# An attention block inside a transformer layer: the context product with stationary probabilities in halves of 16 bits instead of stationary fp32 values

**Trace summary.** One profiled execution on the slowest core, in us unless ns is written; L12 is line 12 of the kernel. 1 busy time (PEld: TensorE's weight loads), 2 busy tenths in 40 slices (PEclk: granted clock), 3 DMA queues, 4 the chain that ended last, 5 costly groups with the idle time before them and its releaser, 6 DMA issues.

```text
span 3176.2 us, 44712 instructions
## 1 busy us (share of the span) xinstructions
PE 3003.0 (95%) x15376; PEld 1566.1 (49%) x15376; DVE 1969.1 (62%) x3474; ACT 993.8 (31%) x1782; POOL 772.0 (24%) x1193
## 2 busy tenths in 40 slices
PE   3799999999999769999999999999999999999999
PEld 3456666566566534444444444444444444444444
DVE  7666776776666556656555656655655665665565
ACT  3465656656555511111111111111111111111112
POOL 3254544444444211201111111110210210120110
PEclk8899999999999979999999999999999999999999
DMA  3333323232323220010010010010010010000002
GB/s 132 100 95 85 105 82 107 80 106 74 107 85 96 87 100 0 0 41 0 0 41 1 0 40 1 0 40 2 0 40 1 0 40 1 0 6 35 0 0 93
DMA packets 93150, 144.68 MB, mean 46 GB/s; under 512 B 6352, under 2 KB 54480, under 8 KB 92880
## 3 DMA queue, kind: packets, MB, share of 16 engines
q1 hardware_dynamic: 93008, 142.64, 14.6%
HBM read 100.67 MB, written 41.94 MB: 45 GB/s over the span
## 4 chain that ended last, share of the span: by engine, by line
PE 63%; issue 0%; DVE 0%; DVEq 0%; ACT 0%; ACTq 0%
PE bank L76 21%; PE bank L77 21%; PE bank L78 21%; DVE x_all L1307 0%; PE bank L1183 0%; DVEq L1090 0%; ACT yT L1210 0%; DVE acc L1233 0%; DVEq L1302 0%; DVEq L1307 0%; ACT silu_t L1195 0%; ACTq L1200 0%; DVEq L1304 0%; ACT L1193 0%; ACTq L1210 0%
## 5 line engine op out<-in xcount | busy, mean ns | idle before, releaser
L1220 DVE SCALAR_TENSOR_TENSOR mid<-bank,mid_scale,silu_t 128x512 f32<-128x512 f32 x512 | 384.1, 750 | 781.2 <-PE bank L78 781.2
L1191 ACT ACTIVATE silu_t<-bank,g_unscale 128x512 f32<-128x512 f32 x512 | 352.6, 689 | 1644.9 <-PE bank L78 1644.9
L743 DVE TENSOR_REDUCE row_max<-bank 128x1 f32<-128x128 f32 (+3 forms) x512 | 227.7, 485 | 300.9 <-PE bank L628 298.8
L76 PE MATMUL bank<-hT_hi,w_even 128*128 (+1 forms) x1024 | 390.2, 381 | 14.9 <-ACT silu_t L1195 8.3
L1225 DVE TENSOR_TENSOR mid_lo<-mid,mid_hi 128x512 f16<-128x512 f32 x512 | 384.1, 750 | 17.6
L77 PE MATMUL bank<-hT_lo,w_even 128*128 (+1 forms) x1024 | 390.2, 381 | 0.0
L78 PE MATMUL bank<-hT_hi,w_even 128*128 (+1 forms) x1024 | 390.1, 381 | 0.0
L76 PE MATMUL bank<-hT_hi,w_odd 128*128 (+1 forms) x1024 | 388.1, 379 | 0.0
L77 PE MATMUL bank<-hT_lo,w_odd 128*128 (+1 forms) x1024 | 388.1, 379 | 0.0
L78 PE MATMUL bank<-hT_hi,w_odd 128*128 (+1 forms) x1024 | 388.1, 379 | 0.0
L657 PE MATMUL bank<-p,v 128*128 128x512 f32 (+3 forms) x1024 | 310.8, 447 | 12.9 <-POOL p L1016 12.9
(11 more groups left out here) (175 smaller groups left out, 4726.6 us busy)
## 6 DMA issues: line engine op xcount, KB each, us to landing
rows<-qk_split SPq DMA_DIRECT2D x64, 512.0 KB, 3.0
w_even<-rows SPq DMA_DIRECT2D x128, 256.0 KB, 4.4
w_even<-rows SPq DMA_DIRECT2D x128, 128.0 KB, 2.6
w_f<-wg SPq DMA_DIRECT2D x10, 1024.0 KB, 5.0
w_f<-wu SPq DMA_DIRECT2D x10, 1024.0 KB, 7.1
w_f<-wd SPq DMA_DIRECT2D x10, 1024.0 KB, 9.6
x_all<-x SPq DMA_DIRECT2D x8, 512.0 KB, 9.0
x_t<-x SPq DMA_DIRECT2D x8, 512.0 KB, 5.9
```

The costliest lines, as they stand in the source:

```text
L76: nc.tensor.matmul(out, s[0], m[0], start=first, stop=False)
L743: nc.vector.tensor_reduce(row_max[:, h % 2, qt:qt + 1], bank[qt % 2][:, 0:(qt + 1) * P], AX.X, ALU.max).then_inc(max_done, 1)
L1191: nc.scalar.activation(silu_t[:, j % RING], g_bank[j % 2][:], ACT.Silu, scale=g_unscale[:, p:p + 1]).then_inc(silu_done, 1)
L1220: nc.vector.scalar_tensor_tensor(mid32[:, j % 2], u_bank[j % 2][:], mid_scale[:, p:p + 1], silu_t[:, j % RING], ALU.mult, ALU.mult).then_i ...
```

**Starting point.**

| | before |
|---|---|
| median of 3 runs | 3179.26 us (3177.77 to 3180.86) |
| the profiled execution's own time | 3177.96 us |
| its span in the trace | 3176.2 us |
| TensorE busy | 3003.0 us, 95% |
| VectorE busy | 1969.1 us, 62% |
| ScalarE busy | 993.8 us, 31% |
| GpSimd busy | 772.0 us, 24% |
| mean granted TensorE clock | 0.979 of full speed |

**Reference program.**

```python
q, k, v = split(h @ wqkv)                 # (8, 512, 16, 64) each
logits = einsum('bqhd,bkhd->bhqk', rope(q) / 8, rope(k))
probs = softmax(logits + causal)          # 512 x 512 per head
ctx = einsum('bhqk,bkhd->bqhd', probs, v) # the product that is turned round
x = x + ga * (ctx @ wo)
h = layernorm(x) * (1 + cb) + sb
x = x + gb * sum_e((silu(h @ wg[e]) * (h @ wu[e])) @ wd[e])
```

**Modification.** The probabilities become the stationary operand and the values the moving one, and both are split into fp16 halves. A head's context product becomes 30 fp16 products of 64 or 65 columns (ten blocks of 128 keys x 128 queries on or below the diagonal, three passes each; the 65th column holds ones). The result has the queries on the partitions, so that the row sums are a column per tile: VectorE takes a reciprocal of four elements per partition and multiplies, in place of a logarithm and an exponential on ScalarE. Since the output product wants the context's columns on the partitions, four fp32 transposes per pair of heads turn it back, into a bank that the maxima had used. The high halves of probabilities, values and context are written by ScalarE; the low half of the probabilities by VectorE for the six later blocks (768 columns) and by GpSimd for the four diagonal blocks (512 columns); those of values and context by VectorE. The diagonal blocks now lie side by side, so that one instruction of GpSimd masks all four. TensorE's order changes too: the context product of head h - 1 and the transposes stand behind the projection, at the end of head h, and the scaling of a context on VectorE comes one head later.

```diff
-            v32 = sb(st, "v32", [P, 2, TT * HG, P])
+            v_hi = sb(st, "v_hi", [P, 2, TT * HG, VW], F16)
+            v_lo = sb(st, "v_lo", [P, 2, TT * HG, D], F16)
             spare = sb(st, "spare", [P, 2, 2], F16)
             spare32 = sb(st, "spare32", [P, 2])
             row_max = sb(st, "row_max", [P, 2, TT])
             neg_max = sb(st, "neg_max", [P, 2, S], F16)
             p32 = sb(st, "p32", [P, 2, PW])
-            recip = sb(st, "recip", [P, S])
-            ctx32 = sb(st, "ctx32", [P, S])
+            p_hi = sb(st, "p_hi", [P, 2, PW], F16)
+            p_lo = sb(st, "p_lo", [P, 2, PW], F16)
+            inv_sum = sb(st, "inv_sum", [P, 2, TT, 1])
+            ctx_rows = sb(st, "ctx_rows", [P, TT, P])
             ctx_hi = sb(st, "ctx_hi", [P, 2, CC, S], F16)
             ctx_lo = sb(st, "ctx_lo", [P, 2, CC, S], F16)
...
                     def scores_qk(b, h, qt):
                         par, i = (h // HG) % 2, h % HG
+                        hh = H * b + h
                         if i == 0 and qt == 0:
                             pe.wait_ge(q_stacked, STACK * (G * b + h // HG + 1))
                             pe.wait_ge(k_stacked, STACK * (G * b + h // HG + 1))
-                        ready(pe, max_done, TT * (H * b + h) + qt - 1)
-                        nc.tensor.matmul(bank[qt % 2][:, 0:(qt + 1) * P], q_stack[:, par, i, 0, qt * P:(qt + 1) * P],
+                        if qt == 0:
+                            ready(pe, max_done, TT * hh)
+                        if qt == 2:
+                            ready(pe, ctx_split, CC * b + (h - 3) // 2)
+                        if qt == 3:
+                            pe.wait_ge(max_done, TT * hh + 2)
+                        to = row_scores(qt)
+                        nc.tensor.matmul(to, q_stack[:, par, i, 0, qt * P:(qt + 1) * P],
                                          k_stack[:, par, i, 0:(qt + 1) * P], start=True, stop=False)
-                        nc.tensor.matmul(bank[qt % 2][:, qt * P:(qt + 1) * P], ident_unit[:], max_mask[:],
+                        nc.tensor.matmul(to[:, qt * P:], ident_unit[:], max_mask[:],
                                          start=False, stop=True).then_inc(s_full, 1)
-                    def scores_kq(b, h, kt):
+                    def scores_kq(b, h):
                         par, i = (h // HG) % 2, h % HG
                         hh = H * b + h
-                        at = 2 * P if kt == 3 else 0
-                        to = bank[2 + min(kt, 2)][:, at:at + S - kt * P]
-                        rows = slice(kt * P, (kt + 1) * P)
-                        if kt < 3:
-                            ready(pe, exp_done, 3 * (hh - 1) + kt + 1)
-                        if kt == 0:
-                            pe.wait_ge(diag_done, hh + 1)
-                        nc.tensor.matmul(to, k_stack[:, par, i, rows], q_stack[:, par, i, 0, kt * P:], start=True, stop=False)
-                        nc.tensor.matmul(to, k_stack[:, par, i, rows], q_stack[:, par, i, 1, kt * P:], start=False, stop=False)
-                        last = nc.tensor.matmul(to, ones15[:], neg_max[:, h % 2, kt * P:], start=False, stop=True)
-                        if kt != 2:
-                            last.then_inc(st_full, 1)
+                        pe.wait_ge(diag_done, hh + 1)
+                        ready(pe, exp_done, 3 * (hh - 1) + 1)
+                        for kt in range(TT):
+                            rows = slice(kt * P, (kt + 1) * P)
+                            for part in range(2):
+                                nc.tensor.matmul(bank[2][:, rows], k_stack[:, par, i, rows], q_stack[:, par, i, part, rows],
+                                                 start=kt == 0 and part == 0, stop=False)
+                        nc.tensor.matmul(bank[2][:], ones15[:], neg_max[:, h % 2, :], start=False, stop=True).then_inc(st_full, 1)
+                        for kt in range(TT - 1):
+                            rows = slice(kt * P, (kt + 1) * P)
+                            later = slice((kt + 1) * P, S)
+                            to = bank[3][:, 0:3 * P] if kt == 0 else bank[4][:, ROFF[kt] - ROFF[1]:ROFF[kt] - ROFF[1] + (3 - kt) * P]
+                            if kt < 2:
+                                ready(pe, exp_done, 3 * (hh - 1) + 2 + kt)
+                            for part in range(2):
+                                nc.tensor.matmul(to, k_stack[:, par, i, rows], q_stack[:, par, i, part, later],
+                                                 start=part == 0, stop=False)
+                            last = nc.tensor.matmul(to, ones15[:], neg_max[:, h % 2, later], start=False, stop=True)
+                            if kt != 1:
+                                last.then_inc(st_full, 1)
                     def context(b, h):
                         par, i = (h // HG) % 2, h % HG
                         hh = H * b + h
-                        pe.wait_ge(mask_done, hh + 1)
+                        pe.wait_ge(p_hi_done, 2 * hh + 2)
+                        pe.wait_ge(p_lo_done, hh + 1)
+                        pe.wait_ge(p_later_done, hh + 1)
                         if i == 0:
                             pe.wait_ge(pair_free, values_turn(b, h // HG) + 1)
                         ready(pe, ctx_done, hh)
                         for kt in range(TT):
-                            last = nc.tensor.matmul(bank[5][:, kt * P:], v32[:, par, kt * HG + i, :],
-                                                    p32[:, h % 2, WOFF[kt]:WOFF[kt] + S - kt * P],
-                                                    start=kt == 0, stop=kt == TT - 1)
+                            vh, vl = v_hi[:, par, kt * HG + i, 0:D + 1], v_lo[:, par, kt * HG + i, :]
+                            for p_part, values, first in ((p_hi, vh, True), (p_hi, vl, False), (p_lo, vh, False)):
+                                for qt in range(kt, TT):
+                                    at = block_at(kt, qt)
+                                    last = nc.tensor.matmul(bank[5][:, qt * VW:qt * VW + values.shape[1]], p_part[:, h % 2, at:at + P],
+                                                            values, start=first and qt == 0,
+                                                           stop=kt == TT - 1 and p_part is p_lo)
                         last.then_inc(pv_full, 1)
+                    def context_columns(b, h, t):
+                        pe.wait_ge(ctx_done, H * b + h + 1)
+                        pe.wait_ge(max_done, t)
+                        for tt in range(TT):
+                            last = nc.tensor.transpose(bank[0][:, tt * P:(tt + 1) * P], ctx_rows[:, tt, :], ident32[:])
+                        last.then_inc(ct_full, 1)
...
                             if more:
                                 scores_qk(b, h + 1, 0)
                                 scores_qk(b, h + 1, 1)
-                            for kt in range(TT):
-                                scores_kq(b, h, kt)
-                            if not first or h >= 1:
-                                context(*before(b, h))
+                            scores_kq(b, h)
                             if more:
                                 scores_qk(b, h + 1, 2)
                                 scores_qk(b, h + 1, 3)
...
                                 output(b - 1, g, turn(b, h))
                             elif not first and g == 2:
                                 transposes(b - 1, turn(b, h))
+                            if not first or h >= 1:
+                                context(*earlier(b, h, 1))
+                            if h % 2 == 1 and (not first or h >= 3):
+                                context_columns(*earlier(b, h, 2), TT * (H * b + h + 1) + 3 if more else TT * H * B)
...
-                            dve.wait_ge(s_full, TT * hh + qt + 1)
-                            nc.vector.tensor_reduce(row_max[:, h % 2, qt:qt + 1], bank[qt % 2][:, 0:(qt + 1) * P], AX.X,
+                            dve.wait_ge(s_full, TT * hh + max(qt, 1) + 1)
+                            nc.vector.tensor_reduce(row_max[:, h % 2, qt:qt + 1], row_scores(qt), AX.X,
                                                     ALU.max).then_inc(max_done, 1)
...
-                    def values(b, n, t, banks=pair):
+                    def values_lo(b, n, t, banks=pair):
                         dve.wait_ge(pair_full, t + 1)
-                        ready(dve, pv_full, H * b + HG * (n - 1))
                         for half in range(2):
-                            for eo in range(2):
-                                last = nc.vector.tensor_scalar(value_part(v32, n % 2, half, eo), value_source(banks, half, eo),
-                                                               V_SHIFT, None, ALU.mult)
+                            dve.wait_ge(v_hi_done, 2 * (G * b + n) + half + 1)
```

(134 more changed lines are left out.)

**Estimate beforehand.** TensorE was taken to bound the attention stage, busy 149.6 of 160 us. From 3179 us, 83 us of TensorE saving came off and 28 us of new waits were added: 3124 us, range 3055 to 3185 us.

**Outcome.** Change in run time: +2.4%.

The changed kernel took 3258.29 us (median, 3257.42 to 3267.61) against 3180.06 us for the kernel before in the same comparison: a ratio of 1.0242, 95% interval 1.0229 to 1.0255, so 78 us slower. The profiled execution took 3257.42 us, its span 3255.7 us.

A forecast was written before the change was run, and what follows sets the result against it.

The forecast's parts named there:

- TensorE's saving: Attention stage: TensorE shorter by about 0.65 us per head, 83 us in all, between 15 and 145.
- the 30 short products: TensorE, context product: 30 fp16 products replace 2.21 us of fp32 per head, taking 1.25 us, between 0.84 and 1.65.
- The transposes: TensorE, context turned back: two 128-column transposes per head, at most 0.22 us each, taken as 0.3 us for both.
- The work of the other engines: Attention stage: VectorE about 6.2 us per head; ScalarE gains about 1.3 us, drops 1.2; GpSimd gains a 512-column subtraction.
- Its low half of 768 columns: VectorE, probabilities of the later blocks: the added low half takes 1.05 us per head.
- the charge for new waits: Attention stage: 0.2 us per head, some 28 us, with VectorE near the path where it rotates.
- The slower side: Attention stage: short products no faster than 128-column ones, longer chain delaying maxima and diagonals 0.5 us per head; 3220 us; slower 0.18.

**Why the prediction was wrong.**

**The main cause.** The change doesn't only turn the product round, it also moves it: from between the scores and the projection to behind the projection, with its scaling one head later and last in VectorE's list. That order alone costs 85 us: the old fp32 product in the new place took 3266.54 us against 3181.48 us. Put back, the changed kernel took 3179.35 us, 79 us less than the 3258.29 us measured for the change. Either comparison gives the whole 78 us. With the new order in both kernels the conversion takes 3266.54 to 3258.29 us, with the old order in both (and the rows of the context kept twice) 3181.48 to 3179.35 us: it is worth hardly anything in either (in the old order a ratio of 0.9987, 0.9977 to 0.9998, that is 1 to 7 us). The added work isn't free in the new order, since without VectorE's low half of the later blocks the changed kernel took 3196.66 us; but the 85 us come without any added work. The place of the product and the later scaling were moved together in these runs, and what each costs alone was not tried. Nor was the scaling put first in VectorE's list for a head, with the product left behind the projection.

**How the order costs.** In the kernel before, the rotation ran on VectorE beside the context product, which TensorE was at from 603.17 to 605.38 us:

```profile
601.26 0.22 PE L625 MATMUL bank<-w_even 128*128 128x128 f16 x1
...
602.56 0.68 DVE L750 TENSOR_TENSOR rot_part<-bank,cos_t 128x512 f32<-128x512 f32 x1
...
604.35 0.68 DVE L753 TENSOR_TENSOR rot_part<-bank,cos_t 128x512 f32<-128x512 f32 x1
```

At the old place the context product was what TensorE did while VectorE emptied the two banks that the next projection needs. Moved away, it leaves TensorE before the projection with nothing to do: 63 us of waits for the rotation between 100 and 1200 us of the changed kernel, and 21 us with the order put back. Then the moved product waits for the scaling that frees its only bank, and VectorE comes to the scaling last, after rotation, four maxima and the low half of the probabilities: 101 us more, and none among the listed waits with the order put back. The old fp32 product in the new place shows the same two waits, 38 and 53 us. And the next maxima wait for scores that TensorE makes only after the moved product. So two engines, one busy 80% and one 70% of a stretch of the attention stage, work in turns, and a head takes 8.5 us (640 us for 75 heads) instead of 7.8.

**TensorE's saving was there, and larger than forecast.** The prediction gave 1.25 us to the 30 short products, between 0.84 and 1.65; they took 0.90 us at the high clock. The transposes were put at 0.3 us per head; four for a pair of heads took 0.47 us there, 0.235 us per head. The saving is 2.21 - 0.90 - 0.235, about 1.08 us per head, an estimate of 138 us in all from single heads at the high clock, where 83 were forecast and 145 stood as the upper end. The Trainium skill, "TensorE: Matmul & The Clock Gate", section "Wait — 56ns, not 53.3ns?", gives about 25 ns as the least distance of two starts however short a product is; the trace agrees so far that 64 and 65 columns stay above it, at 30 ns with a new 128 x 128 weight load each. The Trainium skill, same page, section "Back-to-back issue gap", gives about 81 ns for a sustained stream of weight loads and products of 128 columns; here eight products of the scores with 128 columns each, every one with its own weight load, start within 0.44 us at the high clock, 55 ns each, and the measurement decides.

**The work of the other engines was about right.** VectorE was put at 6.2 us per head: 449.8 us busy for 75 heads are 6.0. Its low half of 768 columns took 1.26 us on average for 1.05 forecast (single ones between 0.96 and 1.52 us in the timelines). GpSimd's low half costs nothing in the new order: without it the changed kernel took 3258.99 us.

**The step that failed** is the charge for new waits, 0.2 us per head, put down as 28 us (on 128 heads it is 26). It was a guess from busy shares ("VectorE is near the path where it rotates") and priced the added work only. With 138 us saved on TensorE and the kernel 78 us slower, new waits and a lower clock took some 216 us. The new order accounts for about 79 of them. The places of the context product and of its scaling were in the diff, and the prediction never asked what TensorE had been doing while VectorE rotated, nor what stands between one context product and the next when they share one bank. The lines of before gave the answer: the rotation (four times 0.68 us) begins 1.3 us after TensorE's first scores for a head; TensorE then has its scores, and 2.21 us of context product that covered the rest of the rotation. The other 137 us or so were lost in the old order too, where hardly any of the saving arrived (3179.35 us). Two runs show parts of that, told next; where the rest goes stays open.

**The slower side had been priced by another way.** The prediction also named a way to 3220 us: short products as slow as 128-column ones, and a longer chain through ScalarE, GpSimd and VectorE that delays the maxima. The products were fast. Of the chain, GpSimd's low half cost nothing in the new order; its mask was not moved there. With the context product put back before the projection the chain does count: with GpSimd's mask also ahead of its sums of the rotation the kernel took 3138.99 us against 3182.86 us for the kernel before, about 39 us less by the ratios than with the product put back alone. Leaving out VectorE's low half instead gave 3133.57 us, about 44 us less. That second number holds some of the chain as well: VectorE's subtraction had made one of GpSimd's sums take 1.98 us instead of 1.27, and the mask stands behind the sums.

**The clock took a share.** TensorE's mean granted clock between 400 and 1040 us is 0.94 in the changed kernel and 0.98 in the kernel before; 0.5 would be the lower of its two levels, 1.2 GHz, throughout. In the stretch from 640 to 660 us TensorE was busy for only 11.45 of 20 us in the changed kernel, and its clock there is 0.74 on average:

```profile
640.00:660.00 20.00, 11.45 (x128) 8.94 (x125) 8.71 (x16) 10.18 (x21) 11.19 (x11) 0.74 0.48 134
```

The kernel before, at other heads by then but busy throughout, has there

```profile
640.00:660.00 20.00, 20.00 (x124) 12.90 (x122) 13.80 (x30) 11.35 (x24) 4.82 (x13) 1.00 0.22 64
```

The lower clock comes on top of the waits: 0.04 of some 1100 us is about 44 us, an upper estimate, since TensorE is idle in part of that time. Idle and busy time between 400 and 1040 us show both. TensorE's idle time went from 0.36 to 1.74 us per head (29.5 us for 82 heads, 130.7 us for 75). Its busy time fell from 7.45 to 6.79 us per head, by 0.65 us, where the products alone would give 1.08. The lower clock explains some of the 0.4 us between them; how much was not tried.

**What to carry to other kernels.**

Before pricing an operation that moves, ask what the engine did in its old place while another one was finishing something, and what it will do there now; a filler that is taken away costs the wait that it covered. Where two engines hand banks to each other and each has one fixed order, write the ring down, with what each must finish before the other can go on, and add it up: busy shares of 80% and 70% did not mean slack here. When a change does two things, as here a conversion and a new order, price each by itself; here one run with the old work in the new order gave the 85 us of the order, and one with the new work in the old order showed that hardly any of the saving arrived there either.

**What the runs showed of the hardware.**

TensorE's pace for short products with fresh weights was better than expected: 64 or 65 columns every 0.030 us at the high clock, weight loads hidden, so that three fp16 passes took 0.90 us where fp32 took 2.21. At the low clock the same products are 0.055 us apart. The clock fell in a head of the changed kernel with short waits: TensorE had stood 1.45 and then 2.06 us, and some 0.6 us into the next products their distance went from 0.030 to 0.055 us, from the level of 2.4 GHz to that of 1.2 GHz. The four transposes behind them took 0.89 us, and 0.47 us in a head at the high level.

GpSimd's sum was slower beside VectorE's subtraction. In the changed kernel the second of GpSimd's two sums of a rotation, beside which VectorE computed the low half of 768 columns, took 1.98 us; without that low half the same sum took 1.27 us, as both sums do in the kernel before (L1096 is that sum; first the changed kernel, then the one without the low half):

```profile
L1096 POOL TENSOR_TENSOR rot<-rot_part 128x512 f32<-128x512 f32 x38 | 75.3, 1981 | 0.0
```

```profile
L1096 POOL TENSOR_TENSOR rot<-rot_part 128x512 f32<-128x512 f32 x40 | 50.7, 1268 | 0.0
```

VectorE's subtraction itself took 0.96 us in a head in which GpSimd was idle beside it and 1.52 us in one in which GpSimd was at its sums; its length was not isolated in the same way.
